# Order of the sync queue's transfers in the projection stage, and a new layout of V in memory

### What does this kernel compute?

```python
emb = jax.nn.silu(_sin_emb(timestep)) @ W_ada + b_ada
scale, shift = jnp.split(emb[:, None, :], 2, axis=-1)
x = _ln(src) * (1.0 + scale) + shift
q = (x @ Wq + bq).reshape(B, S, N_HEAD, HEAD_DIM).transpose(0, 2, 1, 3)
k = (x @ Wk + bk).reshape(B, S, N_HEAD, HEAD_DIM).transpose(0, 2, 1, 3)
v = (x @ Wv + bv).reshape(B, S, N_HEAD, HEAD_DIM).transpose(0, 2, 1, 3)
scores = jnp.einsum('bhqd,bhkd->bhqk', q / math.sqrt(HEAD_DIM), k)
scores = scores + attention_bias
scores = jnp.where(src_mask, -jnp.inf, scores.astype(jnp.float32))
```

### Which lines change?

In the first stage's sync queue, the rows' store of chunk n moves from behind the second part of chunk n-1 to the head of chunk n, ahead of the load of x; the mask's store and the next mask's load move from the head to behind the third part. V's buffer in HBM is laid out with the partition outside the head, so that each partition of a chunk is stored as one run of 12672 bytes in place of 16 runs of 792 bytes; the attention's load of a head reads runs of 792 bytes in both.

```diff
-    v_tiles = v_dram.rearrange("n h p v -> n p h v")
+    v_tiles = v_dram.rearrange("n p h v -> n p (h v)")
...
-            store_rows(0)
             for n in range(N):
                 b, c = divmod(n, NC)
+                store_rows(n)
                 if n + 2 < N:
                     load_x(n + 2)
-                wait_apart(sp, mask_turned, (n + 1) * NS, sp_gate)
-                sp.dma_start(mask8_tiles[n], mask8[:, :, :].bitcast(BF16)).then_inc(mask_stored, 16)
-                if n + 1 < N:
-                    sp.dma_start(mask_in[:, :, :], mask_tiles[n + 1]).then_inc(mask_loaded, 16)
                 for j in range(2 * KD):
                     wait_apart(sp, split, n * (2 * KD) + j + 1, sp_gate)
                     dst = q_tiles if j < KD else k_tiles
                     sp.dma_start(dst[b, j % KD, c], parts[:, j % RING, :, :].bitcast(F32)
                                  ).then_inc(qk_stored[j % RING], 16)
-                    if j == 1 and n + 1 < N:
-                        store_rows(n + 1)
+                    if j == 2:
+                        wait_apart(sp, mask_turned, (n + 1) * NS, sp_gate)
+                        sp.dma_start(mask8_tiles[n], mask8[:, :, :].bitcast(BF16)).then_inc(mask_stored, 16)
+                        if n + 1 < N:
+                            sp.dma_start(mask_in[:, :, :], mask_tiles[n + 1]).then_inc(mask_loaded, 16)
...
-                        act.dma_start(v_tiles[n], v_out.rearrange("p h s t v -> p h (s t v)")).then_inc(v_stored, 16)
+                        act.dma_start(v_tiles[n], v_out.rearrange("p h s t v -> p (h s t v)")).then_inc(v_stored, 16)
...
-    v_rows = v_dram.rearrange("(b c) h p v -> b h p c v", b=B)
+    v_rows = v_dram.rearrange("(b c) p h v -> b h p c v", b=B)
...
-    v = scratch("v", (B * S // CH, H, P, NS * VP), BF16)
+    v = scratch("v", (B * S // CH, P, H, NS * VP), BF16)
```

### Where does the old version spend its time?

The page is one execution under the profiler, slowest core; times in us unless marked ns, Lnnn a source line. Parts: engine busy times, 40 slices in busy tenths (PEclk is TensorE's granted clock), DMA queues, the critical chain, the costliest instruction groups (busy, mean ns, idle before and its releaser), DMA issues. The chain is left out here.

```text
span 4726.0 us, 101565 instructions
## 1 busy us (share of the span) xinstructions
PE 4423.5 (94%) x34769; PEld 3246.3 (69%) x34769; DVE 2728.0 (58%) x7217; ACT 2687.0 (57%) x3823; POOL 2063.5 (44%) x1876
## 2 busy tenths in 40 slices
PE   7886999999999999999999998899999996999998
PEld 6665888888888888888888886555555553444443
DVE  4553777777777777777777775322221123644443
ACT  3444888888888888888888886211111110221221
POOL 6562666666666666666666665100000001221220
PEclk9898999999999999999999998999999998999999
DMA  6678776778777777777777775211101003000000
GB/s 215 223 227 275 273 265 241 264 244 262 246 261 243 265 243 262 245 260 246 262 247 260 254 255 177 55 27 27 27 18 27 18 9 138 18 27 18 27 18 18
DMA packets 273773, 789.77 MB, mean 167 GB/s; under 512 B 85568, under 2 KB 135248, under 8 KB 199120
## 3 DMA queue, kind: packets, MB, share of 16 engines
q1 hardware_dynamic: 256976, 772.35, 49.1%
q10 hardware_dynamic: 16512, 12.98, 1.0%
HBM read 696.77 MB, written 88.48 MB: 166 GB/s over the span
## 5 line engine op out<-in xcount | busy, mean ns | idle before, releaser
L644 POOL TENSOR_TENSOR b_low<-b_probs 128x512 f16<-128x512 f32 x1536 | 1583.9, 1042 | 933.8 <-ACT b_probs L726 922.1
L653 DVE CUSTOM_DVE_ANT_0 b_scores<-b_s_bank,b_scores 128x512 f32<-128x512 f32 x2048 | 1410.2, 689 | 585.2 <-PE b_s_bank L816 512.9
L726 ACT ACTIVATE b_probs<-b_t_bank 128x512 f32<-128x512 f32 x2048 | 1215.3, 594 | 317.4 <-PE b_t_bank L810 317.4
L719 ACT ACTIVATE b_scores<-b_scores,b_shift 128x1024 f32<-128x1024 f32 x1024 | 1169.2, 1142 | 19.1 <-DVE b_lifted L658 19.1
L808 PE MATMUL b_s_bank<-b_kst,b_qst 128*128 128x512 f32 x2046 | 988.4, 483 | 23.5 <-DMA b_mask<-mask 12.8
L810 PE MATMUL b_t_bank<-b_ident,b_scores 128*128 128x128 f32 x6144 | 1003.3, 272 | 0.0
L810 PEld LDWEIGHTS b_t_bank<-b_ident,b_scores 128*128 128x128 f32 x6144 | 797.7, 140 | 143.9 <-issue 0.5
L796 PE MATMUL b_o_bank<-b_vh,b_probs 128*128 128x99 bf16 x8192 | 890.6, 208 | 1.3 <-POOL b_low L644 1.3
L797 PE MATMUL b_o_bank<-b_vh,b_low 128*128 128x66 bf16 x8192 | 862.5, 193 | 0.0
L816 PE MATMUL b_s_bank<-b_mask,b_mask_diag 128*128 128x512 fp8e4 x2046 | 779.2, 381 | 0.0
L796 PEld LDWEIGHTS b_o_bank<-b_vh,b_probs 128*128 128x128 bf16 x8192 | 712.0, 97 | 1.7 <-POOL b_low L644 1.7
(11 more groups left out here) (202 smaller groups left out, 4152.5 us busy)
## 6 DMA issues: line engine op xcount, KB each, us to landing
b_scores<-in_fside SPq DMA_DIRECT2D x512, 1024.0 KB, 5.2
b_qst<-q SPq DMA_DIRECT2D x128, 256.0 KB, 8.3
b_kst<-k SPq DMA_DIRECT2D x128, 256.0 KB, 9.0
q<-a_parts SPq DMA_DIRECT2D x32, 512.0 KB, 9.3
k<-a_parts SPq DMA_DIRECT2D x32, 512.0 KB, 4.6
v<-a_v_out ACTq DMA_DIRECT2D x8, 1584.0 KB, 9.1
b_vh<-v SPq DMA_DIRECT2D x32, 396.0 KB, 12.5
a_x_in<-in_x SPq DMA_DIRECT2D x8, 1024.0 KB, 5.4
```

The costliest lines, as they stand in the source:

```text
L644: pool.tensor_tensor(low[par][:, c, :], probs[par][:, c, :], top[par][:, c, :], ALU.subtract).then_inc(pool_low, 1)
L653: dve.tensor_tensor_reduce(scores[w][:, cols], s_bank[c % SB][:, :], scores[w][:, cols], -1.0, 3.0e38, ALU.add, ALU.min, chunk_min[w % 2][ ...
L719: act.activation(scores[w][:, cols], scores[w][:, cols], ACT.Exp, bias=shift[w][:, 0:1], scale=-1.0).then_inc(exp_done, 1)
L726: act.activation(probs[w % 2][:, c, :], t_bank[c][:, :], ACT.Copy).then_inc(copied, 1)
```

### How fast was the old version?

| what | before |
|---|---|
| time, median of 3 runs | 4725.26 us (4724.74 to 4727.68) |
| the profiled execution's own time | 4727.81 us |
| its span | 4726.0 us |
| granted TensorE clock, mean | 0.975 |
| TensorE busy, 180 to 240 us | 53.36 us |
| DMA busy share, 0 to 60, 60 to 120, 120 to 180, 180 to 240 us | 0.54, 0.78, 0.74, 0.57 |
| store of V (1584 KB), issue to landing, median | 9.1 us |
| rows' store (1024 KB), issue to landing, median | 11.0 us |
| mask's store and mask's load (1024 KB each), median | 6.9 and 9.1 us |
| load of x (1024 KB), median | 5.4 us |
| queue of V's stores: packets, MB | 16512, 12.98 |

### What was predicted before the run?

The first stage was taken as bound by a 44.9 us loop between modulations, not TensorE alone. Saving 7 x 3.9 = 27 us, plus 2 to 3 us, less about 3 us, gave 4698 us, 8 times in 10 between 4683 and 4714.

### Did it help?

Run time stayed within half a per cent, down by 0.44%.

The changed kernel takes 4704.91 us (median of 5 runs, 4704.57 to 4707.19) against 4725.26 us, a ratio of 0.9956 with a 95% interval of 0.9942 to 0.9971. It is faster by 20.35 us; the forecast was 4698 us, between 4683 and 4714 us, so the time lies in the stated range.

The account below looks back on a forecast made before the run.

Parts of the forecast that it names:

- the saving was forecast as 27 us: First stage: seven chunks with the stall, each losing about 3.9 us of loop, 7 x 3.9 = 27 us.
- The first Q store lands in 4 to 5 us, the loop loses 3.9 us: First-stage chunk: first Q store takes 4 to 5 us instead of 8.4 us, so the loop shortens by about 3.9 us.
- Seven chunks have the stall: First stage: seven chunks have ScalarE's wait for the first ring buffer, each saving 3.9 us, 27 us together.
- I take off about 3 us for new meetings: First stage: mask's 2 MB before the fourth Q store, rows' store behind the last K store; about 3 us lost.
- the loop of 41 us: First-stage chunk, modulation start to modulation start: 44.9 us falls to 41 us, still not below TensorE's own work.
- The last chunk may add 2 to 3 us: Last first-stage chunk: no modulation holds GpSimd, Q stores no longer wait for the mask; 2 to 3 us more saved.
- 37.5 us for TensorE's own work: First-stage chunk: TensorE's 12 products of 2.87 us and four turns take about 37.5 us.
- The way to a slower kernel, 4740 us: First stage: rows' store still needs 11 us, modulation and fourth part wait; 6 us cost per chunk against 3.9 gained.

### Why was the prediction right in direction, and which terms were mis-sized?

The forecast was 4698 us (4683 to 4714) and the kernel took 4704.91 us against 4725.26 us. The direction, the loop and the stage were right; the saving was forecast as 27 us and is 20.35 us. That it came this near is in part luck: the terms missed by up to 9 us, and not all to the same side.

**Main cause.** In a chunk of the first stage all engines hang on one loop: GpSimd modulates the next rows, then forms the Q parts (a part is both halves of one Q or K product, 512 KB, in one of the ring's four buffers); their stores give ring buffers back to ScalarE; ScalarE's turned columns lead to the next normalisation and modulation. Before, 2 MB of the mask stood before the first Q store on the sync queue, and 1 MB of rows before the third. With all of it behind the third Q store, ScalarE gets the first buffer 3.8 us after the issue in place of 8.4 us. The loop fell from 45.0 to 42.9 us, and the stage ended 18.4 us earlier. The order of transfers is the main cause: with the order alone changed, the kernel took 4709.79 us against 4723.5 us for the kernel before on the same chip, with the same 3.6 to 3.8 us for the first buffer and the same loop of 42.9 us. V's layout alone gave 4717.41 us against the same 4723.5 us, 6 us with an interval of 0 to 9. What it adds to the new order is not settled: 0.0017 of the time by the ratios (some 8 us), whose intervals overlap, and 1.5 us at the attention's first load by the traces.

**"The first Q store lands in 4 to 5 us, the loop loses 3.9 us": right, and a little short.** In the chunk looked at (181 to 224 us) it is 3.8 us against 8.4 us, 4.6 us less, and the way from there to the last lower rows (VectorE's last lower half of the turned columns) is 0.8 us shorter as well (7.1 us against 7.9 us), mostly because a second wait for the ring inside it, 0.64 us, is gone.

**"Seven chunks have the stall": one too many.** The first pass of the loop had no such crowd, as the mask's transfers had been issued 8 us ahead of the Q stores there: the buffer came back 4.9 us after the issue before and 3.6 us after. That pass even became 1.8 us longer (38.0 to 39.8 us): the last lower rows come 1.6 us sooner after the first Q store's issue, but the normalisation is done 1.5 us later behind them, and the modulation then waits 2.0 us for the rows' store. The seventh pass, behind the last modulation, kept its gain whole, since no modulation follows it: TensorE's first K product of the last chunk comes 58.1 us after the last modulation began before, and 52.5 us after.

**"I take off about 3 us for new meetings": the step that failed.** The rows' store now leaves behind the last K store, and the modulation needs its buffer. The forecast saw that meeting, with some 6 us between, and held it for nearly free. The store landed in 5.7 to 6.5 us there, but only 3.7 to 3.8 us lay between its issue and the normalisation's end, because the eighth part, whose store goes just ahead of it, had waited for the fourth Q store behind the mask's 2 MB: the one new meeting took the slack away from the other. So between the normalisation's end and the modulation's start the wait cost 2.0, 2.8, 2.1, 2.7, 2.2 and 2.6 us in six chunks, 14.4 us together. With a second buffer for the rows, and nothing else changed, the kernel took 4693.65 us, 11.3 us less (its last modulation began 13.2 us sooner), with a loop of 40.7 us: that is the loop of 41 us that the forecast had worked out, and less than its 4698 us. VectorE's wait for the mask's load (1.8 us in the same chunk) is a third meeting. It is partly paid back by a shorter conversion of two pieces of the mask: 2.4 us with GpSimd idle beside it, against 3.5 us before, when GpSimd worked for 1.4 us of it, and 4.6 us where GpSimd worked all along. What is left is 0.8 to 1.9 us in a chunk, by the 10.4 to 11.5 us from the last lower rows to the normalisation's end against 9.6 us.

So the balance of a chunk, on average over the five in the middle, is: 5.6 us gained between the first Q store and the last lower rows, 0.2 us between modulation and first Q store, 2.5 us given back to the rows' store and 1.3 us behind the last lower rows, 2.1 us net.

**"The last chunk may add 2 to 3 us": too small.** From its first K product to the attention's first load it is 18.7 us against 22.9 us, 4.2 us less, where the forecast had 2 to 3 us. Before, its Q parts waited for the mask's conversion (the first, formed by 371.3 us, left at 378.5 us), and ScalarE then idled 6.7 us. With the mask's store moved in that chunk alone the time, 4721.27 us against 4723.5 us, can't be told apart from no change, but the trace shows 3.6 us less from the last modulation to the attention.

**The sum, term by term.** Against seven times 3.9 us, the first pass lost 1.8 us, the five in the middle gained 2.1 us each (10.5 us where the forecast had 19.5), and the one behind the last modulation gained 5.6 us; with the 4.2 us of the last chunk this is the 18.4 us at the attention's first load. The forecast's 37.5 us for TensorE's own work was a little high for its own terms (12 products of 2.87 us and four turns of 0.60 us are 36.8 us), but nothing hung on it.

**The way to a slower kernel, 4740 us, with the rows' store still needing 11 us:** it didn't come, since the store landed in 6.1 us (median). Its 11.0 us before had mostly been the time behind the mask's 2 MB: with the mask's transfers moved and the rows' store still behind two Q stores, it landed in 6.3 us.

**What the changed kernel doesn't tell by itself** is which of the two moves did it, that of the mask's transfers or that of the rows' store. Neither does alone: given V's new layout, moving the mask's transfers alone left 4716.92 us (against 4723.5 us before), the rows' store alone 4716.21 us (against 4724.87 us). Whether the two together are worth more than the sum of both is not shown by the times; in the loop, by one trace of each kernel, they just add up. With the mask moved and the rows' store ahead of the third Q store, the first buffer was back just as soon, but the seventh part waited 3.56 us for the third one. A model by one wait misses this, and so did my expectation of 4688 to 4708 us for that kernel; a ring of four has four waits, and the queue's order decides which of them is last.

The Trainium skill, "DMA: Bandwidth & Descriptors", section "Queues, rings and completion order", says that on each DMA engine the descriptors of a ring are consumed in ring order; the trace agrees: a Q store of 512 KB landed in 8.4 us behind the mask's 2 MB and in 3.8 us ahead of them on the same queue.

### What carries over to other kernels?

Read a store's time from issue to landing as its own time plus that of all that was issued ahead of it: 512 KB took 8.4 us behind 2 MB and 3.8 us in front of them. When a queue is reordered, list for each moved transfer who waits for it next, and work out its new issue time too, since the slack behind it also changes (3.7 us here in place of 6); a transfer moved out of one wait's way lands in another's, and a second buffer may be what makes the move pay in full (11.3 us here). Where several transfers crowd one ring, moving one of them may show little (2 and 4 us here, both together 16 us), so try them together as well.

### What did the runs show of the hardware?

Stores of V, 1584 KB each from 128 partitions, with nothing but their layout changed: under the old order, eight stores in 16512 packets (792 bytes a run) landed in 9.1 us (median) and took 1.0% of the 16 DMA engines' span, in 1152 packets (12672 bytes a run) in 5.2 us and 0.7%. Under the new order it was 7.8 us and 0.9% against 5.2 us and 0.7%; there V's store is issued 11 us ahead of the Q stores, so part of the 9.1 us seems to be other traffic. The Trainium skill, "DMA: Bandwidth & Descriptors", section "Specifications", gives 512 bytes as the smallest transfer for line rate; 792-byte runs were clearly slower here than long ones, and the measurement decides. V's store is issued from ScalarE's queue, yet with its layout alone changed the mask's store on the sync queue landed in 5.1 us in place of 6.9 us (medians) and a chunk's first Q store in 7.8 us in place of 8.4 us. This goes with the section "Issuing engines are not separate DMA queues" of the same page of the Trainium skill, by which both queues run on the same 16 DMA engines.

After a stall of 5.4 us (200.37 to 205.74 us) TensorE came back at the lower clock. The windows of the kernel after (stretch, length, busy time and count of TensorE, its weight loads, VectorE, ScalarE and GpSimd, granted clock, DMA share, GB/s):

```profile
200.00:206.00 6.00, 0.63 (x3) 0.26 (x2) 0.21 (x1) 2.90 (x5) 4.71 (x4) 0.91 0.95 273
206.00:212.00 6.00, 6.00 (x17) 4.83 (x17) 1.87 (x3) 4.68 (x9) 2.56 (x2) 0.52 1.06 350
212.00:218.00 6.00, 6.00 (x27) 4.82 (x26) 4.74 (x6) 1.37 (x2) 1.29 (x1) 1.00 0.97 349
```

It did 17 matmul instructions in the six microseconds behind the stall, granted 0.52 of full speed, about the 1.2 GHz level, and 27 in the next six, granted 1.00, the 2.4 GHz level. The kernel before does the same behind its stall of 6.6 us (0.55 in the next six microseconds). What that costs the loop wasn't tried.
